# Dot products of one sample on 32 stationary columns in place of two samples on 64, and zero paddings and low parts made elsewhere or in larger pieces

### What is the reference?

```python
e = jnp.stack([tbl_0[ids[:, 0]], ..., tbl_25[ids[:, 25]]], axis=1)         # (512, 26, 128)
all_vecs = jnp.concatenate([dense[:, None, :], e], axis=1)                 # (512, 27, 128)
interactions = jnp.einsum('bnd,bmd->bnm', all_vecs, all_vecs)
z = jnp.concatenate([dense, interactions[:, rows, cols]], axis=1)          # rows, cols = triu_indices(27, k=1)
h = jnp.concatenate([z, dense], axis=1)
h = jnp.maximum(h @ W_top1 + b_top1, 0.0)
h = jnp.maximum(h @ W_top2 + b_top2, 0.0)
y = h @ W_top3
```

### What was edited?

A dot product matmul now has one sample: 32 stationary columns, 27 moving columns, four streams on the four quarters of the columns, so twice as many matmuls. A tile fills two banks, tiles alternate between the two pairs, and the wait is for the tile before the last. The host no longer reorders the samples. The first table comes in three pieces instead of four, pieces 0 and 1 on SyncE's queue and piece 2 on ScalarE's; its high and low look-ups are no longer split in halves. Low parts are made by whole tables instead of halves, after the first and third build of a group. The zero padding of `xT` goes from a VectorE memset to a ScalarE copy, that of `gram` from a VectorE memset to four DMAs of zero rows. The sum of the two dense weight blocks stands after all builds, and ScalarE moves unit 12 before its last copies of tile 2.

```diff
-    PIECES = [(0, 2), (2, 5), (5, 8), (8, 10)]
+    PIECES = [(0, 2), (2, 5), (5, 10)]
...
-        def gram_columns(j, columns, c_rows):
+        def gram_columns(t, j, columns, c_rows):
             first, step = columns
-            own = ps_big[QUAD * j:QUAD * j + c_rows, :, :].rearrange("p a (q n) -> p n (a q)", n=2 * QUAD)
-            a = j % 2 * COLS + first - COL0
+            own = ps_big[QUAD * j:QUAD * j + c_rows, 2 * (t % 2):2 * (t % 2) + 2, :].rearrange(
+                "p a (q n) -> p n (a q)", n=QUAD)
+            a = first - COL0
             return own[:, a:a + (CHUNKS - 1) * step + 1:step, :]
...
             sp.dma_start(idx[:, 0, :], ids[:, 0, :]).then_inc(idx_first, 16)
+            load_first(sp, 0)
             load_first(sp, 1)
-            load_first(sp, 3)
...
+            sp.wait_ge(lo_ready, TABLES_TO[3])
+            for g in range(4):
+                rows = slice(QUAD * g + SLOTS, QUAD * g + QUAD)
+                sp.dma_start(gram[rows].rearrange("p r c b -> p r (c b)"), w1_pairs[rows, 0:2, :]
+                             ).then_inc(gram_zeroed, 16)
...
-                else:
-                    pe.wait_ge(gram_dve, t)
-                    pe.wait_ge(gram_act, t)
+                if t == 1:
+                    pe.wait_ge(group_moved, NG)
+                if t >= 2:
+                    pe.wait_ge(gram_dve, t - 1)
+                    pe.wait_ge(gram_act, t - 1)
                 for q in range(QUAD):
-                    if t == 0 and q == QUAD // 2:
-                        pe.wait_ge(group_moved, NG)
-                    bank, at = q // 8, 2 * QUAD * (q % 8)
-                    for k in range(2):
-                        b = P * t + 64 * k + 2 * q
-                        last = nc.tensor.matmul(ps_big[64 * k:64 * k + 64, bank, at:at + 2 * COLS],
-                                                xT[:, b:b + 2, :].rearrange("p s n -> p (s n)"),
-                                                xT[:, b:b + 2, COL0:COL0 + COLS], start=True, stop=True,
-                                                tile_position=(0, 64 * k))
+                    bank, at = 2 * (t % 2) + q // 16, QUAD * (q % 16)
+                    for j in range(4):
+                        b = P * t + QUAD * j + q
+                        last = nc.tensor.matmul(ps_big[QUAD * j:QUAD * j + QUAD, bank, at:at + COLS], xT[:, b, :],
+                                                xT[:, b, COL0:COL0 + COLS], start=True, stop=True,
+                                                tile_position=(0, QUAD * j))
...
-            look_up_first(hi, 0)
-            look_up_first(lo, 0)
-            spread_ids(5, 8)
-            look_up_first(hi, 1)
-            spread_ids(8, NT)
-            look_up_first(lo, 1)
+            look_up_first(hi)
+            spread_ids(5, NT)
+            look_up_first(lo)
...
             for c in range(PC[0]):
-                if c in (4, 8):
-                    take_lo(0, 0, c // 8)
                 build(0, c)
-            for c in range(PC[1]):
-                if c < 4:
-                    take_lo(1, c // 2, c % 2)
-                build(1, c)
-            nc.vector.memset(xT[:, :, SLOTS:], 0.0).then_inc(xT_padded, 1)
-            for p in range(2, NG):
-                build(p, 0)
-                for c in range(1, 2 * PC[p] if p == LAST else PC[p]):
-                    if c <= 2 * len(HOT_GROUPS[p]):
-                        take_lo(p, (c - 1) // 2, (c - 1) % 2)
-                    if p == LAST and c == PC[p] - 2:
-                        nc.vector.memset(gram[:], 0.0).then_inc(gram_zeroed, 1)
-                    if p == LAST and c == PC[p]:
-                        dve.wait_ge(w1_in, 48)
-                        nc.vector.tensor_tensor(w1d[:, 0, :], w1d[:, 0, :], w1d[:, 1, :], ALU.add
-                                                ).then_inc(w1d_added, 1)
+            take_lo(0, 0)
+            for p in range(1, NG):
+                for c in range(2 * PC[p] if p == LAST else PC[p]):
+                    if c in (1, 3)[:len(HOT_GROUPS[p])]:
+                        take_lo(p, c // 2)
                     build(p, c)
-
+            dve.wait_ge(w1_in, 48)
+            nc.vector.tensor_tensor(w1d[:, 0, :], w1d[:, 0, :], w1d[:, 1, :], ALU.add).then_inc(w1d_added, 1)
...
             act.dma_start(ids_int[:, :], hot_ids).then_inc(ids_in, 16)
-            load_first(act, 0)
             load_first(act, 2)
             move_ids(0, 1)
             round_first(0)
             round_first(1)
-            move_ids(1, 3)
+            move_ids(1, 2)
             round_first(2)
-            round_first(3)
-            move_ids(3, 5)
+            move_ids(2, 5)
+            act.wait_ge(still_ready, 1)
+            copy(xT[:, :, SLOTS:], still[:, 0:QUAD - SLOTS].unsqueeze(1).to_broadcast([P, B, QUAD - SLOTS])
+                 ).then_inc(xT_padded, 1)
             round_hi(1)
...
             relu1(1, 3)
+            take_unit(12)
             take_over(2, 3)
-            take_unit(12)
             take_unit(14)
```

More of the change, by code:

```diff
@@ L246, in gram_main @@
                 last = copy(gram[QUAD * g:QUAD * g + SLOTS, t % 2, :, bass.ts(j, QUAD)],
-                            gram_columns(j, SUFFIX_COLUMNS[g], SLOTS))
+                            gram_columns(t, j, SUFFIX_COLUMNS[g], SLOTS))
             return last
@@ L253, in gram_over @@
                 last = copy(gram[QUAD * g:QUAD * g + rows, t % 2, :, bass.ts(j, QUAD)],
-                            gram_columns(j, PREFIX_COLUMNS[g], rows))
+                            gram_columns(t, j, PREFIX_COLUMNS[g], rows))
             return last
@@ L270, in hi_done @@
         def hi_done(j, half):
-            return 2 * j + half + 1 + (len(PIECES) - 2) if j > 0 else (2, 4)[half]
+            return len(PIECES) + 2 * (j - 1) + half + 1
         block = ctx.enter_context(nc.Block())
@@ L284, in _ @@
                 load_tables(sp, p)
-            sp.wait_ge(lo_ready, 2 * TABLES_TO[2])
+            sp.wait_ge(lo_ready, TABLES_TO[2])
             sp.dma_start(w1d[:, 0, :], w1[0:D, :]).then_inc(w1_in, 16)
@@ L329, in spread_ids, with look_up_first @@
                                      start=True, stop=True).then_inc(ids_spread, 1)
-            def look_up_first(part, half):
+            def look_up_first(part):
                 n = PC[0]
-                for c in range(half * n // 2, half * n // 2 + n // 2):
+                for c in range(n):
                     if part is hi:
@@ L336, in look_up_first @@
                         pe.wait_ge(hi_ready, [i for i, (a, e) in enumerate(PIECES) if a <= c][-1] + 1)
-                    elif c == half * n // 2:
-                        pe.wait_ge(lo_ready, half + 1)
+                    elif c == 0:
+                        pe.wait_ge(lo_ready, 1)
                     last = nc.tensor.matmul(ps_big[:, 0, :], part_of(part, 0, 0, c), one_hot[:, c // 2, c % 2, :],
@@ L342, in look_up_first @@
                         last.then_inc(one_hot_used, 1)
-                if part is lo and half == 1:
+                if part is lo:
                     last.then_inc(group_sums, 1)
@@ L353, in look_up @@
                         pe.wait_ge(hi_ready, hi_done(TABLES_TO[p] - 1, 1))
-                        pe.wait_ge(lo_ready, 2 * TABLES_TO[p])
+                        pe.wait_ge(lo_ready, TABLES_TO[p])
                     hot = one_hot[:, (SLOT_AT[p] + c) % RING]
@@ L368, in look_up_half @@
                     pe.wait_ge(hi_ready, hi_done(NT - 1, 1))
-                    pe.wait_ge(lo_ready, 2 * NT)
+                    pe.wait_ge(lo_ready, NT)
                 n = PC[LAST]
@@ L554, in build, with take_lo @@
                 nc.vector.tensor_scalar(dst, src, row, None, ALU.is_equal).then_inc(one_hot_ready, 1)
-            def take_lo(p, i, half):
+            def take_lo(p, i):
                 j = TABLES_TO[p] - len(HOT_GROUPS[p]) + i
[L558 to L561, removed]
+                dve.wait_ge(hi_ready, hi_done(j, 1) if p > 0 else len(PIECES))
+                if p == 2 and i == 0:
                     dve.wait_ge(group_sums, 1)
-                nc.vector.tensor_tensor(part_all(lo, p, i)[:, cs], raw[p][:, i, cs],
-                                        part_all(hi, p, i)[:, cs].bitcast(fp32), ALU.subtract).then_inc(lo_ready, 1)
+                nc.vector.tensor_tensor(part_all(lo, p, i), raw[p][:, i], part_all(hi, p, i).bitcast(fp32),
+                                        ALU.subtract).then_inc(lo_ready, 1)
             def take_unit(s):
@@ L608, in _ @@
             for c in range(PC[0]):
-                if c in (4, 8):
-                    take_lo(0, 0, c // 8)
                 build(0, c)
-            for c in range(PC[1]):
-                if c < 4:
-                    take_lo(1, c // 2, c % 2)
-                build(1, c)
-            nc.vector.memset(xT[:, :, SLOTS:], 0.0).then_inc(xT_padded, 1)
-            for p in range(2, NG):
-                build(p, 0)
```

(26 more changed lines are left out.)

### Where does the old version spend its time?

The page is one execution under the profiler, slowest core; times in us unless marked ns, Lnnn a source line. Parts: engine busy times, 40 slices in busy tenths (PEclk is TensorE's granted clock), DMA queues, the critical chain, the costliest instruction groups (busy, mean ns, idle before and its releaser), DMA issues.

```text
span 109.9 us, 2648 instructions
## 1 busy us (share of the span) xinstructions
PE 103.5 (94%) x1063; PEld 91.6 (83%) x1063; DVE 77.3 (70%) x179; ACT 58.0 (53%) x138; POOL 65.5 (60%) x68
## 2 busy tenths in 40 slices
PE   6879999949999999999999999999999899999992
PEld 6537888828888888899999999999989798999970
DVE  4299999999999999999916903965089421893121
ACT  0894747999429539152416853844065621663110
POOL 3787777877777777887877777777777100000000
PEclk9995899999999999999999999999999999999999
DMA  2999999999999982111112122222122100000000
GB/s 42 242 248 232 253 259 276 270 246 258 258 227 332 331 231 64 40 51 42 33 46 54 49 54 48 63 57 52 49 54 66 30 6 0 6 0 0 0 0 1
DMA packets 6576, 12.55 MB, mean 114 GB/s; under 512 B 2819, under 2 KB 3831, under 8 KB 6437
## 3 DMA queue, kind: packets, MB, share of 16 engines
q1 hardware_dynamic: 4314, 8.12, 29.1%
q0 software_dynamic: 1920, 3.94, 13.8%
q10 hardware_dynamic: 330, 0.34, 0.9%
HBM read 12.39 MB, written 0.00 MB: 113 GB/s over the span
## 4 chain that ended last, share of the span: by engine, by line
PE 73%; DVE 18%; ACT 4%; ACTq 2%; issue 1%; DVEq 0%
PE ps_big L358 20%; PE ps_big L427 14%; PE ps_m L451 13%; DVE one_hot L554 11%; PE ps_m L464 6%; DVE lo L563 6%; PE ps_t L405 5%; PE ps_m L378 5%; PE ps_big L378 4%; PE ps_m L449 4%; ACTq L268 1%; ACT L723 1%; PE ps_t L476 1%; PE ps_m L476 1%; ACT table_mem L253 1%
## 5 line engine op out<-in xcount | busy, mean ns | idle before, releaser
L315 POOL DMA_INDIRECT vecs<-in_tbl,idx x60 | 64.7, 1078 | 19.2 <-issue 18.0
L554 DVE TENSOR_SCALAR one_hot<-ids_b,row_no 125x1024 fp32r<-125x1024 int16 (+1 forms) x62 | 35.7, 621 | 2.1 <-ACT ids_b L723 2.1
L358 PE MATMUL ps_big<-one_hot,hi 125*128 125x512 f32 x64 | 25.3, 395 | 1.5 <-DVE lo L563 1.5
L358 PE MATMUL ps_big<-one_hot,lo 125*128 125x512 f32 x64 | 25.0, 390 | 0.0
L246 DVE COPY table_mem<-ps_big 30x128 f32<-30x128 f32 x32 | 9.0, 282 | 12.0 <-PE ps_big L427 11.4
L692 ACT CAST hi<-table_mem 125x512 fp32r<-125x512 f32 (+1 forms) x20 | 11.5, 642 | 11.1 <-PE ps_big L358 6.5
L451 PE MATMUL ps_m<-table_mem 128*128 128x128 f32 x128 | 16.9, 275 | 0.0
L427 PEld LDWEIGHTS ps_big<-xT 128*64 128x64 f32 x512 | 15.3, 138 | 0.7 <-issue 0.3
L427 PE MATMUL ps_big<-xT 128*64 128x54 f32 x512 | 15.8, 220 | 0.0
L563 DVE TENSOR_TENSOR lo<-table_mem,hi 125x512 fp32r<-125x512 f32 (+1 forms) x22 | 15.6, 710 | 0.0
L451 PEld LDWEIGHTS ps_m<-table_mem 128*128 128x128 f32 x128 | 15.6, 192 | 0.0
(11 more groups left out here) (62 smaller groups left out, 112.1 us busy)
## 6 DMA issues: line engine op xcount, KB each, us to landing
table_mem<-in_tbl SPq DMA_DIRECT2D x8, 448.0 KB
table_mem<-in_tbl SPq DMA_DIRECT2D x2, 560.0 KB
table_mem<-in_w_pairs SPq DMA_DIRECT2D x1, 1024.0 KB, 15.2
vecs<-in_tbl,idx POOLq DMA_INDIRECT x60, 2.9
table_mem<-in_W_top SPq DMA_DIRECT2D x2, 256.0 KB, 11.1
table_mem<-in_W_top SPq DMA_DIRECT2D x1, 512.0 KB, 13.9
table_mem<-in_tbl SPq DMA_DIRECT2D x8, 52.0 KB
dense_s<-in_dense SPq DMA_DIRECT2D x1, 256.0 KB, 7.9
```

What stands on the lines that cost most here:

```text
L315: nc.gpsimd.indirect_dma_start(vecs[:, t % 2, COLD.index(f), :], None, tables[f], bass.IndirectOffsetOnAxis(ap=idx[:, t, f:f + 1].bitcast( ...
L358: last = nc.tensor.matmul(ps_big[:, 2 * (p % 2) + i, :], part_of(part, p, i, c), hot[:, i, :], start=(c == 0 and part is hi), stop=(c == P ...
L554: nc.vector.tensor_scalar(dst, src, row, None, ALU.is_equal).then_inc(one_hot_ready, 1)
```

### How fast was the old version?

| what | value |
|---|---|
| time, median of 3 runs | 111.87 us (111.84 to 113.25) |
| the profiled execution's own time | 111.85 us |
| its span in the profile | 109.9 us |
| TensorE busy | 103.5 us, 94% |
| VectorE busy | 77.3 us, 70% |
| ScalarE busy | 58.0 us, 53% |
| GpSimd busy | 65.5 us, 60% |

### Did it help?

Run time went up by 4.9%.

| kernel | median us (lowest to highest) | against before, with 95% interval |
|---|---|---|
| before | 111.88 (111.84 to 113.25) | |
| after | 118.2 (116.72 to 119.5) | 1.049 (1.035 to 1.063) |

The change makes the kernel 5% slower. The profiled execution of after took 116.72 us, span 114.9 us; before it was 109.9 us. TensorE is busy less (100.0 us against 103.5) in a longer span, so it stands idle 14.9 us where it stood idle 6.4. Executions of after differ by up to 2.8 us. The fastest is the one whose granted clock spent the least time at the lower level (mean clock 0.985 at 116.72 us), but the order is not strict (0.956 at 118.01 us, 0.971 at 118.39, 0.956 at 119.5).

What follows compares the result with a forecast made beforehand. Bounds: VectorE up to 24.6 us, then TensorE, with GpSimd's gathers behind it. From 111.87 us it took off 0.5 us for the fourth tile and 0.7 us of gather slack: 110.7 us, range 109.0 to 113.5.

Steps and rivals of the forecast that it cites:

- If four streams overlap fully: Dot products of a tile: spacing between matmuls falls from about 30 ns to a quarter or so, estimated 2.2 us a tile.
- The fourth tile, forecast to gain 0.5 us: Fourth tile's dot products, behind the last gather: gain pays out in full, 0 to 1.7 us; 3.4 us taken.
- The first three were put at nothing: First three tiles' dot products: any gain counts only as far as it reaches past the last gather.
- The strongest way to the other side: Dot products: 30 ns per weight-and-matmul pair regardless of columns, 7.9 us a tile, total 124.7 us; slower by over 2% given 0.25.
- The head: Start of kernel, paced by VectorE up to 24.6 us: padding moved, low parts merged; TensorE collects about 1.47 us of waiting.
- Moving one unit of samples ahead of four copies: Before the last transposes: unit 12 moved ahead of four gram copies removes a 0.49 us wait.
- The last gather allows 0.6 to 0.8 us: Last transposes: gathers start every 1.25 us, last at 84.64 us, so earlier gains count only up to 0.6 to 0.8 us.

### Why was the prediction wrong?

The main cause of the slowdown: TensorE ran out of instructions. The dot products of a tile (128 samples) are now 512 instructions instead of 256: weight load and matmul, each twice, for every sample, where it was for every two samples. In the traces TensorE gets blocks of 256, in a burst at best one every 3.5 to 3.9 us. The fourth tile goes through 155 pairs at 8.6 ns and then stands still, with every other engine idle too, until the next block is there. The pauses are 1.17 us in the first tile, 1.08 in the second, 0.65 and 1.91 in the third and 1.96 in the fourth. The four tiles take 20.6 us instead of 15.6, as much more as the spans differ (114.9 against 109.9 us); what else was lost and gained, 1.5 us each, cancels.

With the new dot products alone put into the kernel before it took 117.4 us. With each matmul made to stream twice the columns, and not one instruction more, the four tiles took 20.8 us and not 24, and the pauses stood behind the same matmuls. With half the matmuls a tile took 2.1 us, and no pause was longer than 0.17 us. With other work of few instructions moved into the middle of the tiles, tile and work together took 1.0 to 1.4 us less than one after the other; the total stayed at 117.1 us, since the work behind then waited for VectorE.

The Trainium skill, "Runtime: NRT & Kernel Launch", section "Instruction fetch mechanics", says that instructions are refilled in blocks of 16 KiB (256 instructions). By that rule, the trace agrees: 16 KB packets, and 128 pairs between two pauses. It adds that the fetch is hidden because dispatch is slower than the refill; here the trace differs, since at 8.6 ns a pair TensorE stood waiting for a refill 0.65 to 1.96 us at a time, and the measurement decides.

Point by point:

- *If four streams overlap fully, the spacing falls to a quarter of 30 ns, 2.2 us a tile at best.* Right for the spacing: 8.6 ns. The step that failed is the next one, the price of a tile: it was made out of matmuls times spacing, 2.2 to 3.9 us with 3.4 us taken, and nothing was set down for the supply of instructions. The fourth tile, forecast to gain 0.5 us, took 4.46 us and lost 0.6. The first three were put at nothing, since what they gained would wait for the last gather; that holds for gains alone, and they lost 4.4 us. No row of the kernel before could price what happens when TensorE consumes 256 instructions in 1.1 us, but one hint was there: it used 256 in each tile's 3.9 us, and its two closest instruction fetches are 3.80 us apart. It was already near the rate of supply.
- *The strongest way to the other side: 30 ns a pair whatever its columns, 124.7 us.* Right in direction and wrong in mechanism. By an estimate from the fetches a long burst would come to 3.8 us / 128 = 30 ns a pair, but only once what was fetched ahead is used up; of the fourth tile's 256 pairs the first 155 ran at 8.6 ns.
- *The head can give about its 1.5 us of waiting.* It gave 0.5 us up to the first dot products (53.97 against 54.47 us). The third group's look-ups no longer wait for VectorE, but for transposes that wait 1.1 us for ScalarE's moves of the sample numbers.
- *Moving one unit of samples ahead of four copies takes away a wait of 0.5 us.* Right, and a little more: the stretch between the third and the fourth tile's dot products became 0.8 us shorter.
- *The last gather allows 0.6 to 0.8 us.* The bound is real, the number was not: it took the gathers, one every 1.25 us, as independent of the other engines. The same change took two breaks out of VectorE's last one-hot builds, 17 of them run for 6.8 us on end, one gather took 5.6 us beside them, and the last gather started 2.7 us later. With everything but the new dot products the kernel took 110.6 to 116.9 us, TensorE waiting 4.8 us for gathers in the slowest; with the two breaks back that wait was 2.7 us and the median 111.6 us, though the fastest executions of the two hardly differ (110.6 and 110.4 us). In the kernel as changed this is hidden, because TensorE comes later still.
- *The clock* was not in the sum. TensorE had stood idle 1.17 us in the first tile when the granted clock went to the lower level (1.2 GHz) for 3.4 us, and the look-ups behind took 6.48 instead of 4.99 us. The gains of 0.5 and 0.8 us at the head and before the fourth tile about pay for this. Executions of the changed kernel differ by 2.8 us, and the mean granted clock is 0.985 in the fastest and 0.956 to 0.971 in the others.

On the gather beside VectorE, the Trainium skill, "SBUF — State Buffer", section "SBUF: two separate sides", says that GpSimd cannot write its descriptors while VectorE, with an operation in a two-port mode, holds the port pair they share. The trace agrees as far as it goes: a gather of 5.64 us where others take 0.95 us, ending 0.13 us behind the last build, and 1.2 to 2.5 us with breaks in VectorE's work. That it is this port, and that the builds run in such a mode, no run here shows.

What stays open: why the clock fell behind the pause of 1.17 us and not behind those of 1.91 and 1.96 us in the same execution (with doubled streaming there were pauses of up to 1.71 us and the clock stayed at the upper level throughout); and why the kernel with everything but the new dot products has one execution of 110.6 us, whose gathers can hardly have been late.

### What carries over to other kernels?

When matmuls get smaller, count instructions as well as columns: in these traces a burst is bounded by the blocks fetched ahead plus one block of 256 instructions per 3.5 to 3.9 us. Halving the columns and doubling the instructions pays only as far as that supply reaches; in this kernel, 256 instructions in 2.1 us went through, and 512 did not. "Idle before, issue" of 0.5 to 2 us in the middle of a straight run of matmuls, with the instruction queue's packets 3.5 to 3.9 us apart, is how it looks in a profile. And before counting a gain ahead of another engine's unbroken chain (here 60 gathers at 1.25 us), check that the same edit leaves that chain alone. Short breaks in another engine's work can be what it runs on.

### What was not expected of the hardware?

- Four column streams of 32 overlap nearly fully even with fp32 data: 8.6 ns from pair to pair with 27 moving columns, where two streams of 64 with 54 moving columns had 30 ns.
- One block of instructions came at a time: packets took 0.9 to 1.2 us, TensorE went on 2.3 to 2.6 us after a packet's start, and the next packet started 1.2 to 1.4 us after that.
- The long pauses stand at fixed places of the instruction stream: behind the 222nd, 177th, 234th and 155th matmul instruction of the four tiles, with 27 as with 54 moving columns, and in the kernel before with the new dot products alone.
- With two short VectorE operations (0.91 and 0.68 us) taken out of a row of builds, a gather beside them took 5.64 us, and the later ones came 2.6 us later than with both put back (87.88 against 85.33 us for the last). The gather that was running when the builds ended came to its end 0.11 to 0.13 us behind the last build in every kernel where one was held, the kernel before among them (2.47 us long).
